# Two of sixteen embedding stages by one-hot products instead of three

**Profile.** One profiled execution on the slowest core, in us unless ns is written; L12 is line 12 of the kernel. 1 busy time (PEld: TensorE's weight loads), 2 busy tenths in 40 slices (PEclk: granted clock), 3 DMA queues, 4 the chain that ended last, 5 costly groups with the idle time before them and its releaser, 6 DMA issues.

```text
span 246.0 us, 3063 instructions
## 1 busy us (share of the span) xinstructions
PE 232.9 (95%) x1208; PEld 79.4 (32%) x1208; DVE 170.0 (69%) x166; ACT 15.6 (6%) x25; POOL 102.1 (42%) x110
## 2 busy tenths in 40 slices
PE   0599899999999999999999999999999999999996
PEld 0223233333333333333333333333223323333441
DVE  1797607777887878778788787788688688870021
ACT  2000101000000000000000000000100000000112
POOL 3877777777777777777777300000000000000000
DMA  6999999211111111111111000000000000000000
GB/s 182 263 280 383 400 393 326 43 27 31 27 27 29 32 27 28 25 25 27 29 27 27 19 0 1 0 3 0 0 3 0 0 3 0 0 0 3 0 0 0
DMA packets 8167, 16.52 MB, mean 67 GB/s; under 512 B 2395, under 2 KB 3035, under 8 KB 8154
## 3 DMA queue, kind: packets, MB, share of 16 engines
q1 hardware_dynamic: 4552, 12.85, 15.9%
q0 software_dynamic: 3328, 3.41, 7.1%
q10 hardware_dynamic: 274, 0.07, 0.1%
HBM read 16.32 MB, written 0.00 MB: 66 GB/s over the span
## 4 chain that ended last, share of the span: by engine, by line
PE 88%; DVE 5%; issue 3%; DMA 2%; SPq 1%; ACT 0%; DVEq 0%
PE slot L377 41%; PE z_ps L397 24%; PE f_ps L351 10%; PE slot L411 6%; DVE prod L317 4%; PE slot L434 3%; PE slot L382 2%; DMA early<-tbl 2%; PE f_ps L364 2%; PE z_ps L440 1%; DVE prod L322 1%; SPq L218 0%; DVE prod L324 0%; DVE early L306 0%; ACT e_pair L273 0%
## 5 line engine op out<-in xcount | busy, mean ns | idle before, releaser
L317 DVE TENSOR_TENSOR prod<-slot,e_pair 128x1024 f32<-128x1024 f32 x120 | 139.5, 1217 | 43.4 <-PE slot L377 43.1
L256 POOL DMA_INDIRECT gathered<-tbl,ids_sb x104 | 101.4, 975 | 34.6 <-issue 31.4
L377 PE MATMUL slot<-e_pair,k_sb 64*128 64x512 f32 x480 | 115.6, 610 | 0.1
L377 PEld LDWEIGHTS slot<-e_pair,k_sb 64*128 64x128 f32 x480 | 42.3, 186 | 66.3 <-DVE prod L317 34.8
L397 PE MATMUL z_ps<-prod,select 128*32 128x512 f32 x496 | 59.6, 599 | 0.7 <-DVE prod L317 0.7
L351 PE MATMUL f_ps<-early 125*64 125x512 f32 x96 | 23.7, 651 | 9.4 <-DVE early L306 8.7
L397 PEld LDWEIGHTS z_ps<-prod,select 128*32 128x32 f32 x496 | 13.0, 109 | 42.2 <-DVE prod L317 22.9
L306 DVE TENSOR_SCALAR early<-early,row_no 125x1024 f32<-125x1024 int32 x24 | 17.0, 750 | 8.1 <-DMA early<-tbl 6.1
L273 ACT COPY e_pair<-f_ps 128x512 f32<-128x512 f32 x16 | 9.4, 585 | 161.4 <-PE f_ps L364 130.5
L351 PEld LDWEIGHTS f_ps<-early 125*64 125x64 f32 x96 | 7.9, 150 | 24.3 <-issue 20.4
L411 PE MATMUL slot<-early 128*128 128x512 f32 x32 | 14.3, 599 | 0.0
(11 more groups left out here) (18 smaller groups left out, 13.6 us busy)
## 6 DMA issues: line engine op xcount, KB each, us to landing
gathered<-tbl,ids_sb POOLq DMA_INDIRECT x104, 2.5
early<-small_ids SPq DMA_DIRECT2D x3, 512.0 KB
early<-tbl SPq DMA_DIRECT2D x6, 240.0 KB
early<-w SPq DMA_DIRECT2D x1, 1024.0 KB
k_sb<-k_pairs SPq DMA_DIRECT2D x1, 960.0 KB, 21.2
k_sb<-k_pairs SPq DMA_DIRECT2D x1, 896.0 KB, 20.5
k_sb<-k_pairs SPq DMA_DIRECT2D x1, 832.0 KB, 19.3
k_sb<-k_pairs SPq DMA_DIRECT2D x2, 384.0 KB, 12.6
```

The lines of the kernel that those rows point to most:

```text
L256: nc.gpsimd.indirect_dma_start(gathered[:, g % GATHER_BUFS, t, f, :], None, tables[field], bass.IndirectOffsetOnAxis(ap=ids_sb[:, t, field ...
L317: nc.vector.tensor_tensor(to.rearrange("p (f b) -> p f b", f=2), ps[:].rearrange("p (f b) -> p f b", f=2), other, ALU.mult).then_inc(mults ...
L377: last = nc.tensor.matmul(ps[:, f * B:(f + 1) * B], k_sb[rows, n, :], e_pair[rows, l, :], start=True, stop=True)
```

**Old kernel.**

- median of 3 runs: 247.97 us (247.87 to 248.33)
- profiled execution: 247.83 us, span 246.0 us
- TensorE busy: 232.9 us (95% of the span)
- VectorE busy: 170.0 us (69%)
- GpSimd busy: 102.1 us (42%)
- one-hot products, L351: 96 records, 23.7 us
- transposes of gathered rows, L364: 52 records, 8.5 us
- gathers, L256: 104
- comparisons that make one-hots, L306: 24, 17.0 us

**Computes.**

```python
e = jnp.stack([tbl_f[ids[:, f]] for f in range(32)], axis=1)   # 512 x 32 x 64
p, q = e[:, ROW], e[:, COL]                                    # the 496 pairs
kp = jnp.einsum('bpj,ipj->bpi', p, kernel)
z = jnp.sum(kp * q, axis=-1)                                   # 512 x 496
h = jnp.concatenate([z, dense_ctx], axis=1)
h = jnp.maximum(h @ W_top1 + b_top1, 0.0)
h = jnp.maximum(h @ W_top2 + b_top2, 0.0)
y = h @ W_top3
```

**Modification.** Stage 3 leaves the one-hot stages, and its two tables (fields 13 and 19) leave the list of small fields. They go back among the other fields, which are dealt out in order, so the gathered stages now number 14 (112 gathers) and stage 3 is the second of them. The id broadcast and the two table loads of the third one-hot stage are no longer issued; all else follows from these two constants.

```diff
-ONE_HOT_STAGES = (0, 1, 3)
-SMALL_FIELDS = (1, 3, 4, 7, 13, 19)
+ONE_HOT_STAGES = (0, 1)
+SMALL_FIELDS = (1, 3, 4, 7)
```

**Outcome.** Slower: a run takes 1.1% more time than it did.

The kernel after the change takes 251.0 us (median of 4 runs, 250.04 to 251.4) against 248.15 us before (247.87 to 248.63): a ratio of 1.0107, 95% interval 1.0074 to 1.014. It is 2.85 us slower although it does less work on TensorE and VectorE. The profiled execution took 250.04 us, its span is 248.2 us, 2.2 us longer than that of the kernel before.

The account below looks back on a forecast made before the run. TensorE was taken to bound the kernel from 8.67 us on; the 6.4 us saved would be spent waiting for gathered rows. The sum was 247.97 + 4.3 - 1 = 251.3 us, range 249.0 to 253.8.

Parts of the forecast that it names:

- The sum: Whole kernel: 247.97 us, plus 4.3 us for stage 7's late rows, minus 1 us for faster early gathers, gives 251.3 us.
- What the product was worth: TensorE, stage 3: four transposes replace the one-hot product, saving 7.02 - 0.59 = 6.4 us if rows come in time.
- The pace of the gathers: GpSimd's queue: gathers start 1.25 us apart, so eight more ahead make later stages' rows come 10.0 us later.
- about 1 us off for the first sixteen: Gathers 9 to 16, 1.51 us apart: with one one-hot stage fewer some come nearer 1.25 us, saving about 1 us.
- Where the waiting falls: TensorE at stage 7's turn: rows land at 69.2 us, 4.3 us late; stage 8's turn no longer waits.
- The strongest way to the other side: Stages 3 to 7 hardly wait as gathers run much faster; at most 6.4 us back, half gives 244.8 us; faster 0.10.

**Why the prediction was right.**

The forecast was slower, 251.3 us; measured were 251.0 us. The direction and the mechanism were right: eight gathers put ahead of all later ones make TensorE wait for rows. That the number came so near is partly luck. The sum put 3.3 us on the kernel; in the traced run the span grew by 2.2 us (246.0 to 248.2), because the rows came 1.6 us sooner than forecast and a wait that the forecast had not priced added 0.5 us. The three runs without a trace took 0.9 to 1.4 us longer than the traced one (250.91 to 251.4 against 250.04 us); what made them longer is not shown.

**The main cause.** The eight gathers of stage 3 stand in GpSimd's queue ahead of those of every later stage, and push the rows of stages 4 to 7 back by some ten microseconds, past the moment when TensorE wants them: stage 7's last gather starts at 63.98 us, and with the eight issued last at 54.20 us. Taken out, they leave the kernel at 241.84 us; put behind all the others, at 241.56 us; added to the kernel before, with its third one-hot product kept, they make that kernel slower, 253.98 us against 247.34 us (251.22 us in its traced run). What matters is when stage 7 is turned, that is, when TensorE transposes its rows, for behind it the end follows at a fixed distance, in every trace of the case:

| kernel (traced run) | stage 7's last gather starts, us | stage 7 turned, us | span, us | span less turn, us |
|---|---|---|---|---|
| before | 56.63 | 64.78 | 246.0 | 181.2 |
| after | 63.98 | 66.98 | 248.2 | 181.2 |
| no gathers for stage 3 | 55.07 | 59.05 | 240.3 | 181.3 |
| stage 3's gathers last | 54.20 | 58.48 | 239.7 | 181.2 |
| weights loaded late | 64.83 | 67.30 | 248.6 | 181.3 |
| TensorE busy in the wait, 14 products | 63.91 | 70.35 | 251.6 | 181.3 |
| TensorE busy in the wait, 7 products | 64.16 | 66.62 | 247.9 | 181.3 |
| before, with the eight gathers | 65.68 | 68.16 | 249.4 | 181.2 |

Of the five kernels with the eight extra gathers in front, three turn stage 7 within 2.5 us of the start of its last gather, that is, as soon as it has landed. The changed kernel itself does so after 3.0 us, and the one with 14 products, which kept TensorE busy some 5 us past the coming of stage 4's rows, after 6.4 us.

**What the product was worth: right.** The forecast put it at 7.02 - 0.59 = 6.4 us and the kernel without that wait at 241.5 us. With the extra gathers left out, 241.84 us were measured, and 241.56 us with them issued last: 5.5 and 6.4 us under the kernel before as measured beside each (247.34 and 247.94 us).

**The pace of the gathers: right late, too slow early.** The late gathers start 1.25 us apart in both kernels. But the forecast took only about 1 us off for the first sixteen, and in the traces before and after the change the seventeenth started 2.63 us earlier (25.29 against 27.92 us; 0.33 us of that because the first one started earlier, 4.34 against 4.67). Stage 7's rows then came at about 66.5 us, 1.7 us after 64.78 us, in place of the 3.3 us of the sum. Part of the 2.63 us is chance: the seventeenth gather starts at 26.98 to 27.92 us in the two traced kernels with three one-hot stages and at 25.20 to 26.36 us in the six with two.

The gain itself follows the comparisons of ids with row numbers that VectorE makes for the one-hots. In the kernel before, a gather that started at 22.93 us, beside the one-hot comparisons, took 1.41 us (most beside the first two stages' comparisons took 1.02 to 1.09 us); the last comparison began at 26.0 us, and from 27.92 us on a gather took 0.94 us. After the change the last comparison began at 17.9 us and gathers took 0.94 us from 19.05 us on, while the DMA engines were full in both kernels (share 1.04 and 1.03 from 18 to 24 us). So the loss goes with the comparisons and not with the loads:

```profile
20.11 6.69 DVE L306 TENSOR_SCALAR early<-early,row_no 125x1024 f32<-125x1024 int32 x8 [1.12 <-PE f_ps L351]
...
22.93 1.41 POOL L256 DMA_INDIRECT gathered<-tbl,ids_sb  x1 [0.30 <-issue]
```

These are the third stage's eight comparisons and that gather in the kernel before. The same stretch after the change has no comparison and gathers like this one:

```profile
22.79 0.94 POOL L256 DMA_INDIRECT gathered<-tbl,ids_sb  x1 [0.30 <-issue]
```

The Trainium skill, "SBUF — State Buffer", section "SBUF: two separate sides", says that VectorE and GpSimd share a pair of ports, and that a VectorE instruction in a two-port mode keeps GpSimd from writing the descriptors of its DMAs. The trace agrees in kind, with up to 1.41 - 0.94 = 0.47 us per gather; which mode the comparisons ran in no trace here shows.

**Where the waiting falls: wrong.** The forecast worked out the rows of stage 7 alone and took its turn for the wait that ends last. In the changed kernel it was stage 4's: 6.90 us of idling until its last gather, started at 34.03 us, had landed 5.90 us later. The step that failed is that stage 4's rows were not priced: the only landing time in the forecast is 2.5 us, the median of the whole kernel, which holds for stage 7 but not here, where the DMA engines were still full of loads (share 1.03 from 30 to 36 us). In that wait the granted clock fell to 0.50 (38 to 42 us), the lower of its two levels: turn, block and sums took 1.11, 2.01 and 2.16 us in place of 0.59, 1.08 and 1.92 us, and stage 5 followed stage 4 after 8.33 us in place of the 6.57 us that it took at full clock, with products of constants run in the wait: 1.76 us later. Landing and clock together brought stage 7's turn to 66.98 us, some 0.5 us past its rows. The Trainium skill, "DMA: Bandwidth & Descriptors", section "Issuing engines are not separate DMA queues", says that all DMAs run on the same 16 engines and interleave, whoever issues them. The traces agree: stage 4's last gather took 5.90 us to land beside the loads, and with the weights of the last layers loaded late, where it started at 34.86 us, stage 4 was turned 2.47 us after that start.

**Why neither of these is the cause.** Each was removed alone. With the weights loaded late stage 4 was turned 2.65 us earlier and the kernel took 250.36 us; with TensorE kept busy for the clock (seven products) it took 250.29 us, against 251.0 us. In both, the time won was lost again to waits for later rows, the last of them stage 7's, which came near 67.3 and 66.6 us by the gathers' pace alone. So in the changed kernel the late landing and the slow clock sit on top of the gathers' pace, and in its trace they are worth half a microsecond together. No run removed both at once.

**The strongest way to the other side** was that the gathers would run so much faster without the third stage's one-hots that the wait would shrink. That happened in part, 2.63 us in the traces of the ten that the eight gathers take, and left the kernel slower all the same.

**What to carry to other kernels.**

When work moves from one engine's path into another engine's queue, price its place in that queue: add the queue's pace to the start of each later item and compare it with when that item is wanted; here eight gathers of 1.25 us cost more than the 6.4 us they replaced, and cost nothing at the queue's end. The wait that the chain shows needn't be what holds the time: look for the next limit behind it (here 0.5 us away) before curing it. A landing time is to be read in the stretch where the transfer runs; a median of the kernel hid 5.9 us behind 2.5 us.

**What the runs showed of the hardware.**

- Gathers cost GpSimd more beside VectorE's one-hot comparisons (most took 1.01 to 1.41 us) than without them (0.94 us), and not because of full DMA engines: from 18 to 24 us these had a share of 1.04 before and 1.03 after the change, and the gathers that started there took up to 1.41 us before and 0.94 us after.
- TensorE's granted clock fell in 6.9 us of idling (33.1 to 40.0 us), to 0.50 from 38 to 42 us, the lower of its two levels, 1.2 in place of 2.4 GHz; from 44 us on it was 1.00 again. After waits of 3.47 and 3.43 us it was 1.00 in the windows of the traced run, but the runs of that kernel without a trace have a mean of 0.986. Filling the wait with 6.3 us of products of constants kept it at 1.00.
- A float32 product of 128 x 128 x 512 took 12.28 / 14 = 0.88 us at full clock, twice the 0.44 us of each of the 16 one-hot products (7.02 us together), which write only 64 of the 128 partitions.
